# Running a cross-product layer in 64x64 quarters of the systolic array, with the MLP's second layer moved and small copies on ScalarE

## What was changed

C1 and C2 run in 64x64 quarters: the rows (two of the four samples' channels) and the output columns are halved, so one step i has four matmuls in place of one, and BD holds two samples' columns in place of four. The two row halves write different PSUM banks; five banks serve C1 and C2 together. ScalarE copies one bank of eight steps at a time, as many elements as before. CS has one buffer for each parity of the tile. The second MLP layer of the last tile stands between C1 and C2, on TensorE and on ScalarE, and two of the four dense matmuls stand behind the first MLP layer. The linear terms are copied on ScalarE between the copies of M. At the start the first six one-hot rows are made ahead of the work on W1, the small vectors are loaded earlier, eight one-hot steps go ahead of the first M matmul in place of six, and one M matmul fewer lies ahead of the last one-hot step.

```diff
@@ TensorE
-            def tile(n, s, begin):
-                t = 2 * n + s
-                pe.wait_ge(bd_ready, t + 1)
+            def cube(t, s, layer, begin=False):
+                ready, at_l, n_l = ((bd_ready, T, L1), (p_ready, 0, L2))[layer - 1]
+                halves = (((0, C1_HALF), (C1_HALF, G1_ROWS)),
+                          ((G1_ROWS, G1_ROWS + 64), (G1_ROWS + LOW_HALF, PCOLS)))[layer - 1]
+                pe.wait_ge(ready, t + 1)
                 for i in range(NB):
...
-                    mm = nc.tensor.matmul(c_bank(pC1, j)[0:G1_ROWS, at1:at1 + Q * L1].rearrange("p (q l) -> p q l", l=L1),
-                                          P[s][:, i, 0:G1_ROWS], BD[s][:, i, :, T:L2], start=True, stop=True)
...
+                    u = QUADS * (layer - 1) + 2 * (i // SPAN)
+                    if i % SPAN == 0:
+                        if not (begin and u < 4):
+                            pe.wait_ge(c_out, emptied_before(t, u) if u == 0 else emptied_before(t, u + 1))
+                        pe.sem_inc(spans_begun, 1)
+                    at_i = 2 * n_l * (i % SPAN)
+                    for half, (c0, c1) in enumerate(halves):
+                        for r in range(2):
+                            rows = slice(64 * r, 64 * r + 64)
+                            mm = nc.tensor.matmul(
+                                c_bank(u + r)[64 * half:64 * half + c1 - c0, at_i:at_i + 2 * n_l
+                                              ].rearrange("p (q l) -> p q l", l=n_l),
+                                P[s][rows, i, c0:c1], BD[s][rows, i, :, at_l:L2], start=True, stop=True)
+                            if i % SPAN == SPAN - 1 and half == 1:
+                                mm.then_inc(c_done, 1)
@@ TensorE, z and the first layer
-                pe.wait_ge(c1_out, QUADS * (t + 1))
-                for c in range(N1 // 128):
-                    mm1(c, A1d, densT[:, bass.ds(t * TILE, TILE)], start=(c % 2 == 0), stop=False)
-
-                pe.wait_ge(c2_out, QUADS * (t + 1))
+                pe.wait_ge(c_out, GROUPS * (t + 1))
+                dense = densT[:, bass.ds(t * TILE, TILE)]
+                for c in range(2):
+                    mm1(c, A1d, dense, start=(c == 0), stop=False)
...
+                    if c0 == 2:
+                        for c in (c0, c0 + 1):
+                            last = mm1(c, A1d, dense, start=False, stop=True)
@@ TensorE, order
+            def steady(t, s):
+                cube(t, s, 1)
+                mlp2(t - 1)
+                cube(t, s, 2)
+                mlp3(t - 1)
+                z_and_mlp1(t, s)
+            steady(1, 1)
             with pe.Fori(1, NPAIR) as n:
                 for s in range(2):
-                    mlp2(t - 1, t)
-                    tile(n, s, False)
-                    mlp3(t - 1)
-                    z_and_mlp1(t)
+                    steady(2 * n + s, s)
@@ ScalarE
+            def linear_terms(y):
+                for u, v in parts(first(y), y + 1):
+                    r = CROW[y] + u - first(y) + (0 if group(y) == 2 else ONES1_AT)
+                    nc.scalar.copy(Tc[:, ONES2 if group(y) == 2 else S_PACK - 1, r:r + v - u],
+                                   W1s[:, at(u, y):at(v - 1, y) + 1:step_i(u)]).then_inc(linear_out, 1)
+                for u, v in parts(0, A) if y >= A else []:
...
+            def evict(t, s, layer):
+                at_l, n_l, rows = ((C1_AT, L1, C1_ROWS), (0, L2, C2_ROWS))[layer - 1]
+                by_sample = CS[s][0:rows, at_l:at_l + n_l, :].rearrange("p l (i r q) -> p r i q l", r=2, q=Q // 2)
                 for j in range(QUADS):
...
+                    u = QUADS * (layer - 1) + j
+                    act.wait_ge(c_done, GROUPS * t + u + 1)
+                    nc.scalar.copy(by_sample[:, j % 2, SPAN * (j // 2):SPAN * (j // 2 + 1)],
+                                   c_bank(u)[0:rows, 0:2 * SPAN * n_l].rearrange("p (i q l) -> p i q l", q=Q // 2, l=n_l)
+                                   ).then_inc(c_out, 1)
...
+            def steady(t, s):
+                evict(t, s, 1)
+                mlp2(t - 1)
+                evict(t, s, 2)
+                mlp3(t - 1)
                 z_rows(t)
                 mlp1(t)
-                mlp2(t)
...
+            def m_and_linear(lo, hi):
+                for l in range(lo, hi):
+                    empty(l, l + 1)
+                    if l == 0:
+                        act.wait_ge(cleared, 3)
+                    if l >= 2:
+                        linear_terms(l - 2)
@@ VectorE
+            one_hot(0, HOT_FIRST)
             dve.wait_ge(w1_loaded, 16)
...
+            one_hot(HOT_FIRST, HOT_STEPS)
...
-                        nc.vector.tensor_copy(BD[s][r, :, q, u:v], XT[s][r, :, u:v])
+                        nc.vector.tensor_copy(BD[s][r, :, q % 2, u:v], XT[s][r, :, u:v])
...
             tile(0, 0, True)
-            linear_terms()
             fold()
```

More of the change, by code:

```diff
@@ L43 @@
 NB = K
-QUAD = 4
-QUADS = NB // QUAD
+QUADS = 8
 NPAIR = NT // 2
@@ L68 @@
 PCOLS = G1_ROWS + G2_ROWS
+C1_HALF = G1_ROWS // 2
+assert G1_ROWS == 2 * C1_HALF and C1_HALF <= 64 < 64 + C1_HALF
+C1_SINGLES = 64 + G1_PAIRS - C1_HALF
+C1_ROWS = 64 + C1_HALF
+SECOND = 19
+LOW_HALF = ROW[SECOND]
+C2_GAP = 64 - LOW_HALF
+assert 0 <= C2_GAP and G2_ROWS - LOW_HALF == 64
+C2_PAIRS = G2_PAIRS + C2_GAP
+C2_ROWS = G2_ROWS + C2_GAP
+CROW = [r + (C2_GAP if y >= SECOND else 0) for y, r in enumerate(ROW)]
+SPAN = 8
 L2 = F + 1
@@ L95 @@
 HOT_BUFFERS = 6
-HOT_AHEAD = 6
+HOT_AHEAD = 8
+HOT_FIRST = 6
+HOT_LAST = [5, 13]
 X_STEPS = len(CHUNKS) + 1
@@ L159, in tower_kernel @@
         P = [P0[:], cut("P", "p (i c) -> p i c", c=PCOLS)]
-        BD = [sb("BD0", [128, NB, Q, L2])[:], sb("BD1", [128, NB, Q, L2])[:]]
+        BD = [sb("BD0", [128, NB, 2, L2])[:], sb("BD1", [128, NB, 2, L2])[:]]
         XT = [sb("XT0", [128, NB, F])[:], cut("XT", "p (i f) -> p i f", f=F)]
-        CS = sb("CS", [128, CSLOTS, TILE])
-        Tc = sb("Tc", [128, SLOTS, H])[:]
+        CS_EVEN = sb("CS_EVEN", [128, CSLOTS, TILE])
+        CS_ODD = sb("CS_ODD", [128, CSLOTS, TILE])
+        Tc = CS_ODD[:, 0:SLOTS, :]
+        CS = [CS_EVEN, CS_ODD]
         W2T = sb("W2T", [128, F, H])
@@ L169, in tower_kernel @@
         ONE_HOT = flat_p[:, 0:HOT_BUFFERS * B].rearrange("p (o b) -> p o b", b=B)
-        flat_cs = CS[:].rearrange("p l b -> p (l b)")
+        flat_cs = CS_EVEN[:].rearrange("p l b -> p (l b)")
         TABLE = flat_cs[0:HOT_ROWS, 0:HOT_STEPS * K].rearrange("p (o c k) -> p o c k", c=HOT_CHUNKS, k=K)
@@ L193, in tower_kernel, with c_bank, emptied_before @@
         Y = W2T[0:1, 0:B // H, :].rearrange("p l h -> p (l h)")
-        pC2 = [bank("pC2a"), bank("pC2b")]
-        pC1 = [bank("pC1a"), bank("pC1b"), bank("pC1c")]
+        pC = [bank(f"pC{b}") for b in range(5)]
         pX, pY, pZ = bank("pX"), bank("pY"), bank("pZ")
-        Z = [pC1[0][:, 0:TILE], pZ[:, 0:TILE]]
-        H1 = [pX, pX, pC1[1], pC1[1]]
+        Z = [pY[:, 2 * TILE:3 * TILE], pZ[:, 0:TILE]]
+        H1 = [pX[:, 0:TILE], pX[:, TILE:2 * TILE], pZ[:, 0:TILE], pZ[:, TILE:2 * TILE]]
         H2 = [pY[:, 0:TILE], pX[:, 0:TILE]]
         Y_ROW = pY[0:1, TILE:2 * TILE]
[L206 to L211, removed]
+        GROUPS = 2 * QUADS
+        def c_bank(u):
+            return pC[u % len(pC)]
+        def emptied_before(t, u):
+            if u >= len(pC):
+                return GROUPS * t + u - len(pC) + 1
+            return GROUPS * (t - 1) + max(v for v in range(GROUPS) if v % len(pC) == u) + 1
         ids_first = sem("ids_first")
@@ L218, in tower_kernel @@
         hot_ids_loaded = [sem(f"hot_ids_loaded_{o}") for o in range(HOT)]
+        tables_loaded = sem("tables_loaded")
         hot_made = sem("hot_made")
@@ L239, in tower_kernel @@
         p_ready = sem("p_ready")
[L240 to L243, removed]
+        c_done = sem("c_done")
+        c_out = sem("c_out")
+        spans_begun = sem("spans_begun")
+        linear_out = sem("linear_out")
         g_stored = sem("g_stored")
@@ L261, in tower_kernel @@
         prep = prep1 + prep2
-        BANKS1 = [*pC2, *pC1, pX]
+        BANKS1 = [*pC, pX]
         HOT_BANKS = [pY, pZ]
@@ L269, in tower_kernel @@
         G_BACK = 16 * (2 + len(CROSS_ROWS))
+        LINEAR = sum(len(parts(first(y), y + 1)) + (len(parts(0, A)) if y >= A else 0) for y in range(F))
         def prep_bank(i):
@@ L279, in _ @@
             sp.dma_start(row_no[:], hot_rows).then_inc(hot_loaded, 16)
+            sp.dma_start(cols[:], vectors).then_inc(rows_loaded, 16)
             sp.dma_start(IDS_HOT[:, 0], hot_ids[0:1].broadcast_to([HOT_ROWS, B])).then_inc(hot_ids_loaded[0], 16)
@@ L283, in _ @@
                 sp.dma_start(TABLE[:, o], tables[o].rearrange("(p c) k -> p c k", c=HOT_CHUNKS)
-                             ).then_inc(hot_loaded, 16)
-            sp.dma_start(cols[:], vectors).then_inc(rows_loaded, 16)
+                             ).then_inc(tables_loaded, 16)
             for o in range(1, HOT):
```

(162 more changed lines are left out.)

2 lines of the change are left out of this document (1 added, 1 removed).

## The computation

```python
def _cin_layer(x_prev, x0, W, b):
    return jnp.einsum('bik,bjk,hij->bhk', x_prev, x0, W) + b[None, :, None]
e = jnp.stack([tbl_0[ids[:, 0]], ..., tbl_25[ids[:, 25]]], axis=1)   # (1024, 26, 32)
x1 = _cin_layer(e, e, W1, b1)
x2 = _cin_layer(x1, e, W2, b2)
z = jnp.sum(jnp.concatenate([x1, x2], axis=1), axis=-1)             # (1024, 256)
h = jnp.concatenate([z, dense_ctx], axis=1)
h = jnp.maximum(h @ W_top1 + b_top1, 0.0)                             # 272 -> 512
h = jnp.maximum(h @ W_top2 + b_top2, 0.0)                             # 512 -> 256
y = h @ W_top3                                                        # 256 -> 1
```

## The kernel as it stood

| what | value |
|---|---|
| profiled execution's own time | 294.85 us |
| span of the profiled execution | 293.0 us |
| mean granted TensorE clock | 0.971 of full speed |
| TensorE matmul (PE) busy | 258.0 us, 88% |
| TensorE weight load (PEld) busy | 221.3 us, 76% |
| VectorE (DVE) busy | 165.7 us, 57% |
| ScalarE (ACT) busy | 148.9 us, 51% |
| GpSimd (POOL) busy | 179.6 us, 61%; last busy slice is the 34th of 40 (one slice is 7.3 us) |
| chain that ended last, by engine | PE 73%, DVE 12%, ACT 8%, DMA 3%, issue 2%, SPq 1% |

### One profiled run, no edit

One profiled execution on the slowest core, in us unless ns is written; L12 is line 12 of the kernel. 1 busy time (PEld: TensorE's weight loads), 2 busy tenths in 40 slices (PEclk: granted clock), 3 DMA queues, 4 the chain that ended last, 5 costly groups with the idle time before them and its releaser, 6 DMA issues.

```text
span 293.0 us, 6152 instructions
## 1 busy us (share of the span) xinstructions
PE 258.0 (88%) x2313; PEld 221.3 (76%) x2313; DVE 165.7 (57%) x697; ACT 148.9 (51%) x242; POOL 179.6 (61%) x182
## 2 busy tenths in 40 slices
PE   0099999895058999999999999999999999999997
PEld 0043334495058998999899899989998998999895
DVE  0398746999999997963467255907390936000000
ACT  8603326696024188238706832880595178238703
POOL 5777777777877377777777777777777760000000
PEclk9999999999558999999999999999999999999999
DMA  5893010032031004312600430061044004201400
GB/s 91 227 265 123 13 15 12 13 69 47 9 97 16 4 16 112 91 13 60 145 13 16 100 102 13 17 168 28 12 90 111 13 13 105 70 0 39 135 0 1
DMA packets 28965, 18.19 MB, mean 62 GB/s; under 512 B 4108, under 2 KB 27520, under 8 KB 28949
## 3 DMA queue, kind: packets, MB, share of 16 engines
q1 hardware_dynamic: 23316, 15.08, 19.4%
q0 software_dynamic: 5632, 2.89, 6.5%
HBM read 12.84 MB, written 5.12 MB: 61 GB/s over the span
## 4 chain that ended last, share of the span: by engine, by line
PE 73%; DVE 12%; ACT 8%; DMA 3%; issue 2%; SPq 1%; DVEq 0%
PE pZ L667 21%; PE pC2a L661 10%; ACT CS L555 7%; PE pX L671 5%; PE pC1b L651 4%; PE pC1a L651 4%; PE pC1b L671 4%; DMA cols<-in_vectors 3%; PE pY L635 3%; PE pZ L635 3%; PE pY L714 3%; PE pC1c L651 3%; PE pX L714 2%; PE pC2b L661 2%; DVE P L486 2%
## 5 line engine op out<-in xcount | busy, mean ns | idle before, releaser
L344 POOL DMA_INDIRECT E<-in_tbl,ids_now x132 | 133.8, 1014 | 45.3 <-issue 39.9
L344 POOL DMA_INDIRECT E<-in_tbl,ids_all x44 | 45.1, 1024 | 15.1 <-issue 13.1
L667 PE MATMUL pZ<-CS,arena 124*128 124x128 f32 x416 | 48.6, 277 | 0.0
L667 PEld LDWEIGHTS pZ<-CS,arena 124*128 124x128 f32 x416 | 47.1, 192 | 1.0
L555 ACT COPY CS<-pC2a 124x432 f32<-124x432 f32 x32 | 29.0, 906 | 9.6 <-PE pC2a L661 9.6
L486 DVE TENSOR_TENSOR P<-XT 128x32 f32<-128x32 f32 (+6 forms) x104 | 33.3, 394 | 0.1
L486 DVE TENSOR_TENSOR arena<-arena 128x32 f32<-128x32 f32 (+6 forms) x104 | 33.2, 392 | 0.1
L563 ACT ACTIVATE arena<-pC1a,kb 128x128 f32<-128x128 f32 x8 | 2.9, 367 | 58.1 <-PE pC1a L667 58.1
L555 ACT COPY CS<-pC2b 124x432 f32<-124x432 f32 x32 | 29.1, 910 | 0.0
L382 DVE TENSOR_SCALAR P<-CS,row_no 125x1024 f32<-125x1024 int16 x32 | 22.1, 750 | 3.6 <-issue 3.6
L469 DVE STREAM_TRANSPOSE arena<-E 128x320 f32<-128x320 f32 (+1 forms) x12 | 7.5, 626 | 28.8 <-DMA E<-in_tbl,ids_now 28.6
(11 more groups left out here) (109 smaller groups left out, 470.7 us busy)
## 6 DMA issues: line engine op xcount, KB each, us to landing
packed<-CS SPq DMA_DIRECT2D x8, 510.0 KB
arena<-packed SPq DMA_DIRECT2D x8, 448.0 KB
E<-in_tbl,ids_now POOLq DMA_INDIRECT x132, 2.5
A<-in_w_top SPq DMA_DIRECT2D x2, 512.0 KB
CS<-in_hot_ids SPq DMA_DIRECT2D x4, 250.0 KB
W2T<-in_cw SPq DMA_DIRECT2D x2, 448.0 KB, 14.4
W2T<-in_cw SPq DMA_DIRECT2D x2, 384.0 KB, 11.8
E<-in_tbl,ids_all POOLq DMA_INDIRECT x44, 3.6
```

The source lines that it names most:

```text
L344: nc.gpsimd.indirect_dma_start(out=E[:, s, f - HOT, :], out_offset=None, in_=tables[f], in_offset=bass.IndirectOffsetOnAxis(ap=i.bitcast(U ...
L667: return nc.tensor.matmul(Z[d], TW[0:moving.shape[0], slot, :], moving, **flags)
```

## Expected

The prediction took TensorE and ScalarE to bound each tile, and GpSimd's gathers to limit the sum. A gain of 4.5 us at the start and 10 to 13 us over seven tiles, taken as 14, gave 280.5 us, range 273 to 294.

## Timing with the edit

Run time went up by 49.5%.

| | before | after |
|---|---|---|
| median of the runs | 294.44 us | 440.34 us (437.89 to 442.86, 4 runs) |
| ratio | 1 | 1.495 (95% interval 1.485 to 1.505) |
| span of the profiled execution | 293.0 us | 435.8 us |
| mean granted TensorE clock | 0.971 | 0.812 |
| TensorE matmul busy | 258.0 us | 258.0 us |

The account below looks back on a forecast made before the run.

Parts of the forecast that it names:

- The step that failed: From a tile's first top layer to the next z matmuls: z starts after about 13.5 us, where it took 15.9.
- Quarters overlap: C1 and C2 on TensorE: the quarters' matmuls were expected to overlap, as the one-hot matmuls do (128 of 440 ns, 9.6 us busy).
- the rival that gave 370 us: C1 and C2: quarters run one after another, 8.6 and 14.5 us, some 10 us a tile more; slower overall 0.16.
- ScalarE paces C: C1 and C2: ScalarE's copies keep 663 and 906 ns; eight of each and two activations need 4.3 + 6.3 + 1.0 us.
- The gain of 1.5 to 2 us a tile: Every tile's chain through C: net gain after 0.45 us for two dense matmuls, seven times, 10 to 13 us.
- The start: Before the first tile: 3.7 us from linear terms, 2 from one-hots and M, 1 back for ScalarE's copies; say 4.5 us.
- GpSimd's floor: Last tile: gathers run until about 245 us, so C can't start before about 247, 16.6 us sooner than before.

## Afterwards

### Why the prediction was wrong

**The main cause.** The prediction said 280.5 us and the kernel took 440.3, where the kernel before took 294.4. Of the 145.9 us added, 121.4 are the stores that take C1's rows to DRAM. Quarters put 37 rows of pairs on the low partitions and 23 on the high ones, so the store of 60 rows became two, of 37 and of 23. Neither number has a divisor from 2 to 16. Each of the two stores moved 21 to 22 GB/s, with 7.1% of the sixteen DMA engines busy, which is the work of about one engine; while the 60-row store ran, 75.8% were busy and about 200 GB/s moved. The issues of the second store and of the one behind it took 12.8 and 9.2 us, and the repacked rows were back 31.7 us after C1's last copy. TensorE waited for them 14.0 to 16.3 us in each of the seven tiles behind the first. With these two stores cut into four of 32, 5, 16 and 7 rows, and nothing else changed, the kernel took 318.9 us. The kernel before took 422.3 us with its one store cut into 37 and 23 rows, and 295.2 us with it cut into 30 and 30. The Trainium skill, page "DMA: Bandwidth & Descriptors", section "Why a DMA increments its semaphore by 16 and not by 1", says that the number of engines is the largest up to 16 that divides the slowest dimension of both sides; by that rule 60 rows go to 15 engines, 30 to 15, 37 and 23 to one, and the traces agree: 7.1% of sixteen engines busy against 75.8%.

**The step that failed.** The prediction summed TensorE, ScalarE, VectorE and GpSimd and let z, the product with the folded weights, start as soon as ScalarE was done, with the rest of the tile as before. It held no term for SyncE's stores, though the change gives CS, which they read, a new layout of partitions. In the trace before they had 15 us to spare (C1 copied by 215.9 us, first read at 230.9 us). A repack of 31.7 us uses that up twice.

**Quarters overlap.** The prediction took it that the four matmuls of a step run at the same time on the array. This step was right. While they run, C1's quarter matmul instructions start 15 ns apart on average (104 in 1.54 us), against 67 ns for full-array ones; with eight for two, that makes 118 ns a step in place of 133. C2's start 20 ns apart (64 in 1.30 us), 163 ns a step, against 217 ns at ScalarE's pace with the quarters undone. So the rival that gave 370 us for matmuls one after the other was wrong. The row that the prediction argued from shows less than was read from it: the one-hot matmuls have 128 instructions of 440 ns in 9.6 us busy, but full-array ones also overlap in that count, z's 416 of 277 ns in 48.6 us.

What the prediction left out is that four times the instructions have to arrive. TensorE stalled in C for up to 2.6 us at a time, 126 matmul instructions and their weight loads apart, or a multiple of that, 24 times and 30.3 us in all with the two stores cut into those four. Unrolling TensorE's loop took 9.6 us off (318.9 to 309.3). In the loop's first pass, which no jump leads into, C1 had one stall of 1.27 us; the same code behind the jump back had three, of 1.72, 2.53 and 1.68 us. With the quarters undone and all else of the change kept the stalls were gone and the time was 288.7 us. So two of the three stalls behind the jump are shown to come from the jump; that the stalls left in straight-line code are waits for instructions too is argued from their spacing. The Trainium skill, page "Runtime: NRT & Kernel Launch", section "Instruction fetch mechanics", states blocks of 256 instructions and that a taken branch breaks the sequential prefetch; the 252 instructions between stalls and the two stalls that left with the jump agree. It calls a block's crossing mostly hidden, which holds in the kernel before, where such a block lasts 8 us or more, and not here, where it lasts 2.

**ScalarE paces C.** The prediction let ScalarE's copies, with their sizes kept, set the time of C1 and C2. They did keep their sizes: four C1 copies in 2.2 to 2.3 us and four C2 copies in 3.1 us, as estimated. They weren't the pace in the end, because TensorE's stalls kept ScalarE idle. The gain of 1.5 to 2 us a tile never came: even with the two stores cut into those four, a tile took 30.5 us on average (z starts at 88.0 us in the first tile and at 301.8 in the last), against 26.4 before.

**The start.** 4.5 us were forecast, from the linear terms on ScalarE and the earlier one-hots. 4.4 us were measured with the quarters undone (first dense matmul ahead of z at 87.3 us for 91.7).

**The sum and GpSimd's floor.** The terms as written, 4.5 us at the start and 10 to 13 us in the tiles, make 14.5 to 17.5 us; the prediction took 14, because GpSimd's gathers, read as running until about 245 us, were to keep the last tile from starting earlier. The last gather of the trace before ended at 240.7 us, in the 33rd of the page's 40 slices and not the 34th, so this floor lay some 4 us lower. It was never reached, since the last tile came later than before.

**The clock.** The waits also cost beside their length. Each of the seven waits of 14 us or more ended at a granted clock of 0.50, the lower of its two levels (1.2 GHz), and behind the one that ended at 283.2 us sixteen z matmul instructions took 3.41 us, where they take 1.79 us at full clock. After the first tile's wait of 1.1 us the clock was still 1.00 and they took 1.79 us. The first line is the stretch behind that wait (us, length us, TensorE busy, weight loads, VectorE, ScalarE, GpSimd, granted clock, DMA share, GB/s), the second the same sixteen in the first tile (start us, us):

```profile
283.20:287.80 4.60, 4.60 (x21) 4.60 (x22) 0.00 (x0) 0.37 (x1) 0.00 (x0) 0.50 0.00 0
97.28 1.79 PE pZ L701 x16
```

### What to carry to other kernels

A new layout of partitions changes every DMA that reads them. List those transfers with their row counts, and cut them so that each count has a large divisor up to 16: 60 became 37 and 23, and a transfer off the path became 45% of the chain. Check that many small matmuls are worth their instructions, by multiplying the count by the pace; at 15 ns a matmul instruction TensorE ran out of instructions. If idle times read "issue" and recur after an equal number of instructions, look at the code and its jumps, and not at the data alone.

### What the runs showed of the hardware that was not expected

- A store of 37 or 23 rows of 17 x 512 B runs at 21 to 22 GB/s, one of 60 at about 200 GB/s, and two of 30 cost no more than one of 60 (295.2 against 294.6 us). The next DMA's issue is held for 9 to 13 us behind such a store.
- Instructions of quarter matmuls of 64x64 with 36 columns start 15 ns apart on average, those with 54 columns 20 ns (64 in 1.30 us). At a granted clock of 0.50 they lost little: 126 with 36 columns took 2.32 us, 18 ns each.
- At that pace TensorE stalls for up to 2.6 us, with no semaphore to end the wait, every 252 instructions or a multiple of them, and for longer just behind a jump. During these stalls and after them the granted clock fell (mean 0.60 from 188.8 to 199.4 us), and z's 52 instructions took 7.63 us in one tile and 6.00 in another.
- Packets of 16 kB on the instruction queue stopped at 171 us in the kernel before, whose loop has 984 matmul and weight-load instructions in a pass, and came until 302 us with the 2520 of the quarters (the two slow stores cut into four). No run tells at which size between the two this begins.
